# Scores of the coming unit moved ahead of transposes and weighted values in each attention step

### What does this kernel compute?

```python
def attention(memory, query, b, seq_len):        # query: layernorm(x), 32 x 256 x 256
    k_mem, v_mem = jnp.split(memory, 2, axis=2)   # memory: 32 x 256 x 512
    Q = split_heads(query, 16) * 16 ** (-0.5)
    logits = jnp.einsum('bhqd,bhkd->bhqk', Q, split_heads(k_mem, 16)) + b
    logits = logits + MASK_VALUE * (1.0 - valid)[:, None, None, :]
    weights = jax.nn.softmax(logits, axis=-1)
    return jnp.einsum('bhqk,bhkd->bhqd', weights, split_heads(v_mem, 16))

x = x + attention(ctx, layernorm(x), b, itok)
x = x + ffn(layernorm(x), ...)                    # shared expert + top 2 of 8 experts
```

### Which lines change?

In `step`, the call of `scores` moves from behind the transposes of `turns` and the weighted values to directly behind `scores_t`. The steps with something in `turns` are 2 (`turn_o`), 4 (`turns4`), 5 (`turns5`) and 6 (`turn_xn`); `weigh` stands in the even steps. Steps 1, 3 and 7 have neither, and their order stays as it is. No operation, size or wait is added or taken away.

```diff
                     if cur:
                         scores_t(b, p, s)
+                    if s < 2 and cur:
+                        scores(b, p, U - 2 + s)
+                    elif s >= 2 and nxt:
+                        scores(b + 1, q, s - 2)
                     wb, wp, wg = (b - 1, q, G - 1) if s == 0 else (b, p, s // 2 - 1)
                     weighs = s % 2 == 0 and (prev if s == 0 else cur)
                     for f in turns:
                         f()
                     if weighs:
                         weigh(wb, wp, wg)
-                    if s < 2 and cur:
-                        scores(b, p, U - 2 + s)
-                    elif s >= 2 and nxt:
-                        scores(b + 1, q, s - 2)
                     for f in after:
                         f()
```

### Where does the old version spend its time?

The page is one execution under the profiler, slowest core; times in us unless marked ns, Lnnn a source line. Parts: engine busy times, 40 slices in busy tenths (PEclk is TensorE's granted clock), DMA queues, the critical chain, the costliest instruction groups (busy, mean ns, idle before and its releaser), DMA issues. The chain is left out here.

```text
span 1736.0 us, 40722 instructions
## 1 busy us (share of the span) xinstructions
PE 1585.1 (91%) x12580; PEld 1321.8 (76%) x12580; DVE 1262.4 (73%) x2911; ACT 973.9 (56%) x1814; POOL 929.9 (54%) x1352
## 2 busy tenths in 40 slices
PE   5999999999999999999999479999999999988886
PEld 3677777777777777777776368888989898888776
DVE  6888888888888888888887465656565555567764
ACT  3765555555555555555556145656555555555553
POOL 6455676666667666666764354444443434354444
PEclk9999999999999999999999689999999999999888
DMA  6323233232323324233323466666666666666662
GB/s 211 113 74 112 98 113 101 90 128 79 122 96 110 102 89 130 79 122 96 110 92 117 139 184 163 139 161 142 160 139 161 140 160 137 143 159 163 171 163 26
DMA packets 164489, 218.56 MB, mean 126 GB/s; under 512 B 12492, under 2 KB 123596, under 8 KB 164428
## 3 DMA queue, kind: packets, MB, share of 16 engines
q1 hardware_dynamic: 136684, 181.20, 32.5%
q0 software_dynamic: 27744, 36.59, 13.0%
HBM read 141.09 MB, written 76.66 MB: 125 GB/s over the span
## 5 line engine op out<-in xcount | busy, mean ns | idle before, releaser
L1311 POOL DMA_INDIRECT out_rows<-y_out,idx x150 | 236.1, 1574 | 405.1 <-ACT y_out L1444 356.4
L659 DVE TENSOR_REDUCE negm<-s_ps 128x2 f32<-128x512 f32 x512 | 328.3, 682 | 22.8 <-PE s_ps L910 20.1
L846 ACT ACTIVATE prob<-st_ps 128x512 f32<-128x512 f32 x512 | 279.9, 603 | 38.8 <-PE st_ps L922 32.4
L1389 PE MATMUL y<-w_hi,h_hi 128*128 128x256 f32 x600 | 175.4, 292 | 13.2 <-DVE h_lo L1520 13.2
L1520 DVE TENSOR_TENSOR h_lo<-h_full,h_hi 128x512 fp32r<-128x512 f32 (+1 forms) x180 | 148.0, 822 | 53.2 <-ACT h_hi L1459 53.2
L858 ACT CAST k_rows<-tp 128x512 fp32r<-128x512 f32 x128 | 75.4, 589 | 190.6 <-PE tp L896 190.6
L1389 PE MATMUL y<-w_lo,h_hi 128*128 128x256 f32 x600 | 174.0, 290 | 0.0
L1389 PE MATMUL y<-w_hi,h_lo 128*128 128x256 f32 x600 | 173.7, 290 | 0.0
L1453 ACT ACTIVATE act_g<-gate 128x512 f32<-128x512 f32 (+1 forms) x180 | 94.9, 527 | 130.5 <-PE up L1369 130.2
L951 PE MATMUL ff<-fx_hi,w_hi 128*128 128x256 f32 x448 | 139.8, 312 | 28.2 <-DVE fh L683 28.1
L1508 DVE TENSOR_TENSOR w_lo<-w_raw,w_hi 128x1024 fp32r<-128x1024 f32 x118 | 143.3, 1224 | 29.4 <-ACT w_hi L1433 29.4
(11 more groups left out here) (212 smaller groups left out, 4469.9 us busy)
## 6 DMA issues: line engine op xcount, KB each, us to landing
w_raw<-in_L_ffn_ew SPq DMA_DIRECT2D x129, 512.0 KB, 4.8
slot_rows<-zeros SPq DMA_DIRECT2D x43, 516.0 KB, 9.5
stages<-xn_rows SPq DMA_DIRECT2D x64, 258.0 KB, 5.1
c_in<-in_ctx SPq DMA_DIRECT2D x32, 512.0 KB, 4.3
rows<-slot_rows SPq DMA_DIRECT2D x28, 516.0 KB, 4.3
xn_rows<-xn SPq DMA_DIRECT2D x32, 258.0 KB, 2.7
x_in<-in_x SPq DMA_DIRECT2D x32, 256.0 KB, 4.5
x_res<-in_x SPq DMA_DIRECT2D x32, 256.0 KB, 2.8
```

Source lines behind the costliest of these rows:

```text
L659: v.tensor_reduce(negm[:, j, mine], s_ps[:, a * HALF:(a + 1) * HALF].rearrange("p (h s) -> p h s", h=2), AX.X, ALU.max, negate=True).then_ ...
L846: a.activation(prob[:, s % 4, cols], st_ps[:, cols], ACT.Exp).then_inc(exp_done, 1)
L1311: g.indirect_dma_start(out, bass.IndirectOffsetOnAxis(ap=idx[p][:, c:c + 1], axis=0), y_out[p][:, c, :], None, compute_op=ALU.add).then_in ...
L1389: last = t.matmul(y[:, k, c * D:(c + 1) * D], a[:, hc, tok:tok + P], b[:, at:at + D], start=(m == 0), stop=(m == 3 * HC - 1))
```

### What were the times without the change?

| | before |
|---|---|
| time, median of 3 runs | 1736.39 us (1735.51 to 1738.57) |
| profiled execution | 1738.21 us, its span 1736.0 us |
| TensorE matmul (PE) busy | 1585.1 us, 91% |
| TensorE weight load (PEld) busy | 1321.8 us, 76% |
| VectorE (DVE) busy | 1262.4 us, 73% |
| ScalarE (ACT) busy | 973.9 us, 56% |
| GpSimd (POOL) busy | 929.9 us, 54% |
| 400 to 840 us, inside the attention phase | PE 415.19 us, DVE 377.12 us, ACT 257.32 us of 440 us |
| granted clock of TensorE in that stretch | 0.98 |

### What was predicted before the run?

TensorE and VectorE, waiting for each other in every batch, were taken to bound the attention phase. 15 pairs x (2 x 0.4 + 1.0 + 0.5) = 34.5 us, less about 10, left some 25 us: 1761 us, range 1741 to 1777.

### What happened to the run time?

Change in run time: +1.5%.

| | before | after |
|---|---|---|
| time, median | 1737.48 us (1735.51 to 1742.36, 4 runs) | 1764.03 us (1760.58 to 1768.6, 4 runs) |
| ratio | | 1.015, 95% interval 1.0115 to 1.0186 |
| profiled execution, its span | 1736.0 us | 1764.7 us |
| TensorE matmul (PE) busy | 1585.1 us, 91% | 1590.1 us, 90% |
| VectorE (DVE) busy | 1262.4 us, 73% | 1232.6 us, 70% |

The change costs 26.6 us in the medians. In the two traces the attention phase is 33.5 us longer; what follows the last output transposes, where no code differs, took 773.6 us before and 768.8 us after. That part took 766 to 775 us over all the traces of this study, so a single span is good to a few microseconds, and the medians decide.

The account below looks back on a forecast made before the run.

Parts of the forecast that it names:

- The cause that it named: Attention phase: TensorE and VectorE wait for each other in every batch, so a delay at such a meeting is not hidden.
- the delay of step 2: Step 2, every batch: scores ahead of the output transposes delay VectorE's next work by 0.4 us, 2 x 0.4 per pair.
- Even batches: Step 6: TensorE idles until VectorE's maxima free the bank; transposes, weighted values and router logits come 1.0 us later.
- Odd batches: Step 6 in batches of the other parity: less VectorE work, so half the cost was taken, 0.5 us.
- The 10 us taken back: Whole sum: slack and closer packing of two score groups of the same shape should recover about 10 us.
- The other side: Maxima early enough in most batches, packing saves some 10 us: 1727 us; chance 0.14 for faster by over 0.2%.

### Why was the prediction right, and where its terms were wrong?

The prediction was slower, 1761 us with a range of 1741 to 1777 us; measured were 1764.03 us, 26.6 us more than before. The cause that it named holds. Its terms don't: the delay of step 2 wasn't there, the clock's loss wasn't in it, and what it took back had another source. That the sum came within 3 us of the time is luck.

**The main cause is the wait in step 6.** There the scores of the coming unit need a bank whose row maxima VectorE is still computing. In the old order TensorE filled that time with the transposes of the normalized tokens and the weighted values; in the new one it stands idle, and these two, the router behind them and VectorE's logits all come later. In a batch of the changed kernel TensorE waited 0.73 + 0.22 us there, and the router started 1.35 us later than before, counted from the output transposes. With the old order restored in step 6 alone the kernel took 1737.68 us, a ratio of 1.0007 to the kernel before. With step 6 alone in the new order it took 1778.73 us. With VectorE's maxima put ahead of 1.1 us of other work the loss fell from 26.6 to 14 us (1751.51 us), and the same move without the new order gave nothing (1741.72 us).

**Even batches: 1.0 us predicted, 1.3 us plus a clock loss measured.** The prediction had TensorE stand until the maxima are there and the router come 1.0 us later. The mechanism was right, the size too small. Four of the twelve even batches from 6 to 28 took 31.74 us on average (31.63 to 31.79), against 30.48 us before, so the stall is worth 1.26 us. Five took 33.26 us, 1.52 us more, and three 32.13 us, 0.39 us more: 12 x 1.26 + 5 x 1.52 + 3 x 0.39 = 23.9 us, which is what was measured. What those eight have over the four goes with TensorE's clock. Windows of the changed kernel: two even batches with the odd one between them, and 2 us in each of the even ones (busy time of PE, PEld, DVE, ACT, POOL; granted clock; DMA share; GB/s):

```profile
707.06:740.41 33.35, 29.38 (x270) 22.97 (x269) 25.12 (x78) 17.91 (x37) 17.84 (x31) 0.95 0.28 97
740.41:770.63 30.22, 28.04 (x272) 22.25 (x270) 24.83 (x70) 17.81 (x36) 22.00 (x39) 1.00 0.31 101
770.63:802.42 31.79, 29.21 (x270) 23.43 (x268) 25.15 (x78) 17.93 (x37) 17.88 (x31) 0.95 0.30 103
725.00:727.00 2.00, 2.00 (x19) 0.98 (x12) 0.91 (x2) 0.21 (x1) 1.82 (x3) 0.50 0.00 0
776.00:778.00 2.00, 2.00 (x13) 2.00 (x14) 2.00 (x8) 1.09 (x2) 0.25 (x1) 0.50 0.27 66
```

Each of the two even batches has one spell at half the granted clock (0.50, the 1.2 GHz level; else 2.4 GHz). In the one of 31.79 us it comes right after the wait of step 3, whose scores wait for maxima too (1.20 + 0.22 us), and is free, because TensorE has to wait for VectorE's gated product behind it anyway. The first matmul behind that wait, in both batches, 11.33 and 11.32 us after the output transposes:

```profile
781.96 0.38 PE L951 MATMUL ff<-fx_hi,w_hi 128*128 128x256 f32 x1 [0.21 <-DVE fh L683]
```

```profile
718.38 0.38 PE L951 MATMUL ff<-fx_hi,w_hi 128*128 128x256 f32 x1 [1.59 <-DVE fh L683]
```

The slow spell only took up 1.38 us of idle time. In the batch of 33.35 us it comes behind the wait of step 6, on the way to the router, where nothing follows that would take it up:

```profile
723.93 0.66 PE L1076 MATMUL tp<-ident,xn 128*128 128x128 f32 x4
724.52 1.89 PE L936 MATMUL pv<-prob,v_and_one 128*32 128x256 f32 x16
...
728.63 0.95 PE L1091 MATMUL tp<-rw_sb,xnT 128*128 128x8 f32 x8
```

The weighted values take 1.89 us in place of 1.07 us, and the router starts at 21.57 us in place of 20.00 us. Between 100 and 950 us the kernel before had nine such spells, eight of them behind step 3, where they cost nothing that shows: its even batches with one took 30.37 to 30.54 us, those without 30.39 to 30.53 us. The changed kernel had 14, five of them behind the wait of step 6. In the three batches of 32.13 us the spell came ahead of step 6 and brought TensorE there 1.0 to 1.5 us late, so that most of the wait for the maxima was gone (0.17 us of idle time in place of 0.95 us). On the clock the Trainium skill, page "TensorE: Matmul & The Clock Gate", section "A second HAM failure mode: psum-queue depth-cycling", says that short idles between groups of matmuls make the clock swing between its two levels; the trace agrees, with 0.50 and 1.00 as the two and a wait ahead of each spell shown here.

**Odd batches: 0.5 us predicted, 0.6 us there, nothing visible.** The prediction took half of the even batches' cost. The delay is in the rows. Step 6 of an odd batch before (21), from the transposed scores to the router 4.19 us:

```profile
669.03 0.59 PE L922 MATMUL st_ps<-qm_rows,k_rows 64*128 64x256 f32 x4
...
673.22 0.95 PE L1091 MATMUL tp<-rw_sb,xnT 128*128 128x8 f32 x8
```

After (23), 4.78 us:

```profile
753.13 0.70 PE L922 MATMUL st_ps<-qm_rows,k_rows 64*128 64x256 f32 x4
754.00 0.88 PE L910 MATMUL s_ps<-k_rows,q_rows 64*128 64x256 f32 x4 [0.17 <-issue]
...
757.91 0.95 PE L1091 MATMUL tp<-rw_sb,xnT 128*128 128x8 f32 x8
```

Yet the odd batches took 30.27 us in both kernels, because TensorE came to step 6 about 0.9 us earlier. That is the step that the prediction lacked: a gain on another engine. In the old order VectorE's add of attention and residual overlapped a two-input subtraction of GpSimd and took 1.46 to 1.55 us; in the new one it took 0.68 us, and these 0.8 us hid the loss. Where the new order met the long add, with GpSimd's list as it was (the kernel with VectorE's maxima ahead of 1.1 us of other work, which odd batches don't have), the add took 1.37 us and an odd batch 30.86 us, 0.6 us more than in the kernel before. When GpSimd's list was reordered in the old order, an odd batch took 29.17 us and the kernel 1727.67 us; in the new order it took 30.72 us and the kernel 1771.67 us. These two kernels are 44.0 us apart, but their adds differ in length, and the reordering also shortened other operations of VectorE in both.

**Step 2: 0.4 us in each batch predicted, nothing measured.** The output transposes start 0.66 us after the transposed scores and no longer 0.43 us, so 0.23 us later and not 0.4 us. In return the moved scores pack more tightly behind the transposed scores, which have the same shape: in step 0 transposed scores, scores and weighted values together hold TensorE for 1.67 us where they held it for 1.87 us. With steps 0, 2, 4 and 5 in the new order and step 6 in the old the kernel took 1737.68 us, as much as before. The 12 us of this term weren't there; how much of the later start the closer packing pays for wasn't separated.

**The 10 us taken back** were a guess, put down to slack and closer packing. The packing is there, but no run shows it to outweigh the later start in step 2. What was taken back came from the shorter add: an odd batch of the new order took 30.86 us with the long add and 30.27 us with the short one, which over 15 odd batches is an estimate of 9 us. Ahead of this guess the prediction had 34.5 us, and 26.6 + 9 us gives much the same; but 12 of its 34.5 us were the delay of step 2, and the clock's 5 x 1.52 + 3 x 0.39 = 8.8 us were not in it. The two errors nearly cancel, which is luck.

**The other side** asked for maxima early enough for the stall to vanish. In the even batches TensorE waited for them in step 6, 0.73 + 0.22 us, unless it came there late itself. In the odd ones its matmuls were idle for 0.17 us, and the router still came 0.6 us later behind the transposed scores.

**What stays open.** The kernel with step 6 alone in the new order was 14.7 us slower than the full change, and 10.6 us in the two traces; 7.7 us of these lie in batches 5 to 28. Its batches without a slow spell took nearly the same (31.8 and 30.35 us), but ten lost 1.3 to 1.6 us to one in or behind step 6 (seven even, three odd), where the changed kernel has the five even batches, the three of 32.13 us and one odd batch of 31.04 us: some 5 of the 7.7 us. Why the slow spells fall where they do in one order and not in the other wasn't settled, nor the rest of the 14.7 us. Nor did any run hold the clock fixed, so the clock's share rests on comparing batches within one trace.

### What carries over to other kernels?

Before a producer is moved ahead of other work, look at what frees its buffer: if the consumer's last pass over it ends later than the producer can now start, the work that stood between was the cover, and it now comes later by the whole gap. An order may be harmless in four of five places and lose all in one; move them one at a time, and read for each whether the consumer is waiting for data or the producer for the buffer. A class of iterations that seems untouched may be hiding a loss behind something that shifted elsewhere, so compare the durations of single operations on the other engines, and not only the waits.

### What did the runs show of the hardware?

- VectorE's add with two inputs in SBUF took 0.68 us in the odd batches of the changed kernel, where GpSimd's two-input subtraction (1.26 to 1.28 us) was over, and 1.36 to 1.78 us in the odd batches from 7 on of every kernel in which the subtraction began first. It ended 0.54 to 0.55 us after the subtraction each time. The Trainium skill, page "SBUF — State Buffer", section "SBUF: two separate sides", says that VectorE with two SBUF inputs and a GpSimd operation that reads SBUF take a shared port pair as an exclusive lock, and that the later one blocks fully. The traces agree. VectorE's row maxima, which read one input from PSUM, took 0.65 to 0.69 us each in all eight traces.
- A spell at half the granted clock lasted 3.4 to 3.5 us, and some lasted 6.8 to 6.9 us. One behind the wait of step 6 cost 1.5 us on the path to the router; behind step 3 in the kernel before, the batches with one were no longer than those without.
- In steps 0 and 2 TensorE started scores 0.34 us after transposed scores of the same shape, and weighted values or transposes of other shapes 0.43 to 0.44 us after them.
